# Two-layer attention kernel: key slots by halves of the 128 rows, products on 64 rows in pairs, value sums two steps at a time

### What is the reference?

```
scores = q @ k.T * scale            # 256 own queries x 1024 keys
w      = softmax(scores, axis=-1)   # exp(scores - max), divided by its sum
out    = w @ v
```

### Which lines change?

A key slot now belongs to one head: its first 64 rows hold keys 0 to 511 and its last 64 rows keys 512 to 1,023; a query slot holds the same queries in both halves. Every score product and every half of a peak is a product on 64 rows. The scores of one bank read one half of the rows, those of the other bank the other half; between them stands the half of a peak that reads the other rows. The sums of two steps are issued one after the other behind every second step, with four buffers of exps. Of steps with two peaks three stay; the last peak is made in step 49, before in step 44. The slots are filled by 12 groups of products (10 before), some of them later; the DMAs of attention 1 load queries into both halves. Work beside the steps (output of attention 0, routing) moves to later steps, and `beside_the_end` is gone. The core of the diff:

```diff
-THREE_BANKS = 2 * 49
-UP_AT = (52, 54, 57, 60)
+THREE_BANKS = 2 * 55
+UP_AT = (54, 56, 58, 60)
...
-SLOTS = [("k", 0, 0), ("q", 0, 0), ("k", 1, 0), ("k", 0, 1), ("k", 1, 1),
-         ("q", 0, 1), ("k", 0, 2), ("k", 1, 2), ("k", 0, 3), ("k", 1, 3)]
-SLOTS_OF = [3, 10]
-FIRST_PAIRS = 5
...
-FILLS = (1, 1, 0, 1, 0, 1, 1, 2, 0, 0, 0, 0)
+FILLS = (1, 1, 0, 1, 0, 1, 0, 1, 1, 1, 1, 1)
 CONV_AT = {2: ("keys", 0), 4: ("keys", 1), 7: ("values", 0), 9: ("values", 1), 10: ("queries", 0)}
-TWO_PEAKS = (0, 1, 3, 7, 12, 17, 22, 27)
+TWO_PEAKS = (0, 1, 3)
 TURN_AFTER, TURN_BEFORE = 3, 4
+KEEP_AFTER = 2
...
-        kslot = [sb(f"kslot{a}", [P, PAIRS, SEQ], BF16) for a in range(2)]
+        kslot = [sb(f"kslot{a}", [P, HEADS, BLK], BF16) for a in range(2)]
...
+        def m_row(a):
+
+            return HD if a else MROW
+
+        def rows_of(a, half, extra=PARTS):
+
+            return slice(HALF * half, HALF * half + m_row(a) + extra)
+
+        def half_of(s, par):
+
+            return s // BT ^ par
+
+        def key_tile(s, par):
+
+            return BT * half_of(s, par) + s % BT
...
+        def sums_bank(g):
+
+            return ps[:, 6 if g in (1, 3) else 7, 0:OWN]
...
-                return qk2[:, step % 2, at:at + width]
+                return (qk2, qk)[step % 4 // 2][:, step % 2, at:at + width]
...
-            beside = {36: (lambda: heads_out(0),), 45: (expert_norm,), 47: (expert_normed,), 49: (keep_out1,),
-                      51: (route_start,), 53: (route_probs, lambda: route_best(3, 4)),
-                      54: (lambda: route_best(5, 6), route_difference), 56: (route_gates,), 58: (keep_gates,),
-                      60: (expert_bias,)}
+            beside = {44: (lambda: heads_out(0),), 47: (expert_norm,), 49: (expert_normed,), 51: (keep_out1,),
+                      53: (route_start,), 55: (route_probs, lambda: route_best(3, 4)),
+                      56: (lambda: route_best(5, 6), route_difference), 58: (route_gates,), 59: (keep_gates,),
+                      61: (expert_bias,)}
...
-                            at = (part * FILLED + u) * P
-                            ins = mm(ps[:, bank, :], sel_k[:, at:at + P], k_parts[:, part, blk(s)], start=part == 0,
-                                     stop=part == PARTS - 1)
+                            at = (part * FILLED + n // 2) * P + n % 2 * HALF
+                            for side in range(2):
+                                ins = mm(ps[HALF * side:HALF * (side + 1), bank, :], sel_k[:, at:at + HALF],
+                                         k_parts[:, part, blk(side)], start=part == 0, stop=part == PARTS - 1)
...
+            def peak_half(n, bank, half):
+
+                _, a, _, h, qt = peak_of(n)
+                rows = rows_of(a, half, 0)
+                return mm(ps[:, bank + half, :], qslot[a][rows, h, tile(qt)], kslot[a][rows, h, :], start=True, stop=True)
...
-                for pair in range(GH // 2):
-                    h = GH * (g % GROUPS) + 2 * pair + par
-                    ins = mm(ps[:, score_bank(n), pair * OWN:(pair + 1) * OWN], kslot[a][:, h // 2, tile(s)],
-                             qslot[a][:, own_slot(h), :], start=True, stop=True)
+                rows = rows_of(a, half_of(s, par))
+                for m in range(GH // 2):
+                    h = GH * (g % GROUPS) + 2 * par + m
+                    ins = mm(ps[:, score_bank(n), m * OWN:(m + 1) * OWN], kslot[a][rows, h, tile(s % BT)],
+                             qslot[a][rows, h, :], start=True, stop=True)
...
-                if s == 0 and g:
-                    pe.wait_ge(S["o_kept"], g)
+                if s == 0 and g == 1:
+                    pe.wait_ge(S["bq_kept"], 1)
+                if s == 0 and g >= 2:
+                    pe.wait_ge(S["o_kept"], g if g > GROUPS else g - 1)
                 if s == 0 and g % GROUPS == 0:
                     pe.wait_ge(S["lv_kept" if a == 0 else "bv_kept"], 2)
                 pe.wait_ge(S["probs_done"], 2 * step + 2)
                 for i in range(GH):
-                    ins = mm(ps[VW * i:VW * (i + 1), 7, 0:OWN], va[a][:, s, GH * (g % GROUPS) + i, :],
-                             probs_of(a, step, (i % 2) * 2 * OWN + (i // 2) * OWN, OWN), start=s == 0, stop=s == KT - 1)
+                    ins = mm(sums_bank(g)[VW * i:VW * (i + 1), :], va[a][:, key_tile(s, i // 2), GH * (g % GROUPS) + i, :],
+                             probs_of(a, step, i * OWN, OWN), start=s == 0, stop=s == KT - 1)
...
-            for g in range(ALL_G):
-                for s in range(KT):
-                    t = KT * g + s
-                    ahead = divmod(t + 1, KT)
-                    first = 2 if t == 0 else 0
-                    for item in RING_STEPS[t][:first]:
-                        ring_work(*item)
-                    if ahead[0] < ALL_G:
-                        key_scores(*ahead, 0)
-                    for item in RING_STEPS[t][first:first + 1]:
-                        ring_work(*item)
-                    if ahead[0] < ALL_G:
-                        key_scores(*ahead, 1)
-                    for item in RING_STEPS[t][first + 1:]:
-                        ring_work(*item)
-                    sums(g, s)
-                    for step in beside.get(t, ()):
-                        step()
+            for t in range(KT * ALL_G):
+                g, s = divmod(t + 1, KT)
+                peak = RING_STEPS[t][0] if RING_STEPS[t] and RING_STEPS[t][0][0] == "peak" else None
+                if peak:
+                    bank = peak_start(peak[1])
+                if g < ALL_G:
+                    key_scores(g, s, 0)
+                if peak:
+                    peak_half(peak[1], bank, half_of(s, 1))
+                if g < ALL_G:
+                    key_scores(g, s, 1)
+                if peak:
+                    peak_half(peak[1], bank, half_of(s, 0)).then_inc(S["ring_full"], 1)
+                for item in RING_STEPS[t][1 if peak else 0:]:
+                    ring_work(*item)
+                if t and t % 2 == 0:
+                    for step in (t - 2, t - 1):
+                        sums(*divmod(step, KT))
+                for step in beside.get(t, ()):
+                    step()
+            for s in (KT - 2, KT - 1):
+                sums(ALL_G - 1, s)
...
-            for i in range(6):
-                beside_the_end(64 * (i % 2), MROW + PARTS, i % 2)
...
-                if 2 <= step:
-                    act.wait_ge(S["av_steps"], step - 1 if a == 0 else max(step - 3, min(step - 1, KT * GROUPS)))
+                if step >= 4:
+                    act.wait_ge(S["av_steps"], step - 3)
...
+                    if par == 1 and s == 1 and g > GROUPS:
+                        keep(g - 1)
...
-                    if s == KT - 1 and g < ALL_G - 1:
-                        keep(g)
+                    if s == KEEP_AFTER and 0 < g <= GROUPS:
+                        keep(g - 1)
...
-            def clear_queries():
-                pool.wait_ge(S["m2_ready"], 1 + BT)
-                g.memset(words(qslot[1]), 0.0).then_inc(S["slots_set"], 1)
...
-                    sp.dma_start(qslot[1][at, own_slot(h), :].rearrange("p (c t) -> p c t", t=HOWN), by_heads(qb_dram, h)
-                                 ).then_inc(slots_loaded[g], 16)
-                    sp.dma_start(kslot[1][at, h // 2, :].rearrange("p (c t) -> p c t", t=HT), by_heads(kb_dram, h)
-                                 ).then_inc(slots_loaded[g], 16)
+                    for side in range(2):
+                        at = slice(HALF * side, HALF * side + HD)
+                        sp.dma_start(qslot[1][at, h, :].rearrange("p (c t) -> p c t", t=HOWN), by_heads(qb_dram, h)
+                                     ).then_inc(slots_loaded[g], 16)
+                        sp.dma_start(kslot[1][at, h, :].rearrange("p (c t) -> p c t", t=HT),
+                                     by_heads(kb_dram, h)[:, side * chunks:(side + 1) * chunks, :]).then_inc(slots_loaded[g], 16)
...
-                elif g == 3:
-                    load_conv(2)
-                    load_conv(3)
+                elif g in (3, 4):
+                    load_conv(g - 1)
```

More of the change, by code:

```diff
@@ L56 @@
 FIRST_SLOTS = 3
-SLOTS = [("k", 0, 0), ("q", 0, 0), ("k", 1, 0), ("k", 0, 1), ("k", 1, 1),
-         ("q", 0, 1), ("k", 0, 2), ("k", 1, 2), ("k", 0, 3), ("k", 1, 3)]
-SLOTS_OF = [3, 10]
-FIRST_PAIRS = 5
+SLOTS = [("q", 0), ("k", 0), ("k", 1), ("q", 1), ("k", 2), ("k", 3), ("q", 2), ("k", 4), ("k", 5), ("q", 3), ("k", 6), ("k", 7)]
 FILLED = PAIRS // 2
+BY_PE = 2 * FILLED
+HALF = P // 2
 AHEAD = 11
-FILLS = (1, 1, 0, 1, 0, 1, 1, 2, 0, 0, 0, 0)
+FILLS = (1, 1, 0, 1, 0, 1, 0, 1, 1, 1, 1, 1)
 CONV_AT = {2: ("keys", 0), 4: ("keys", 1), 7: ("values", 0), 9: ("values", 1), 10: ("queries", 0)}
-TWO_PEAKS = (0, 1, 3, 7, 12, 17, 22, 27)
+TWO_PEAKS = (0, 1, 3)
 TURN_AFTER, TURN_BEFORE = 3, 4
+KEEP_AFTER = 2
 HEAD_SCALE = (1.0 / math.sqrt(HD), 1.0 / 2.828125)
@@ L290, in build @@
         m_rest = sb("m_rest", [P, 2 * GH])
```

(113 more changed lines are left out.)

2 lines of the change are left out of this document (1 added, 1 removed).

### Where does the old version spend its time?

The page is one execution under the profiler, slowest core; times in us unless marked ns, Lnnn a source line. Parts: engine busy times, 40 slices in busy tenths (PEclk is TensorE's granted clock), DMA queues, the critical chain, the costliest instruction groups (busy, mean ns, idle before and its releaser), DMA issues.

```text
span 299.7 us, 4767 instructions; the slowest of 8 cores (298.8 to 299.7 us)
## 1 busy us (share of the span) xinstructions
PE 283.4 (95%) x1752; PEld 160.9 (54%) x1752; DVE 192.4 (64%) x360; ACT 190.7 (64%) x353; POOL 57.7 (19%) x96
## 2 busy tenths in 40 slices
PE   7999999989999999899879999999999899989998
PEld 2455554537455556597635534343344444459994
DVE  3967994989605302336997798887889983514215
ACT  2489875776625537516476376676779699985442
POOL 0093060030003504101041838110110110000000
DMA  6993301000001000000126651029100000000000
GB/s 136 329 291 28 121 1 52 0 0 2 0 0 45 10 0 0 3 0 0 31 78 125 149 167 52 9 25 273 20 1 4 2 1 1 2 0 2 0 3 18
DMA packets 13495, 14.85 MB, mean 50 GB/s; under 512 B 5400, under 2 KB 10016, under 8 KB 13088
## 3 DMA queue, kind: packets, MB, share of 16 engines
q1 hardware_dynamic: 13472, 14.55, 18.6%
HBM read 13.06 MB, written 1.44 MB: 48 GB/s over the span
## 4 chain that ended last, share of the span: by engine, by line
PE 66%; DVE 18%; ACT 11%; issue 3%; DMA 1%; POOL 0%; ACTq 0%; DVEq 0%; POOLq 0%
PE ps L842 12%; DVE neg_m L672 8%; PE ps L1130 7%; PE ps L1152 6%; ACT qk L1581 6%; PE ps L1165 6%; PE ps L1227 5%; PE ps L832 5%; PE ps L1285 5%; PE ps L855 5%; PE ps L983 3%; PE ps L961 3%; PE ps L918 2%; PE ps L973 1%; DMA big<-in_L_attn_x 1%
## 5 line engine op out<-in xcount | busy, mean ns | idle before, releaser
L1581 ACT ACTIVATE qk<-ps 128x512 f32<-128x512 f32 (+1 forms) x128 | 73.5, 600 | 20.3 <-PE ps L1152 19.6
L672 DVE TENSOR_REDUCE neg_m<-ps 128x1 f32<-128x1024 f32 x64 | 76.0, 1221 | 11.0 <-PE ps L1130 10.6
L842 PE MATMUL ps<-we,wf 128*128 128x512 f32 x128 | 57.1, 594 | 0.0
L842 PEld LDWEIGHTS ps<-we,wf 128*128 128x128 f32 x128 | 23.5, 190 | 25.3 <-issue 24.9
L1329 ACT ACT_TABLE_LOAD x23 | 29.5, 1283 | 1.1 <-PEq L1917 0.7
L1152 PE MATMUL ps<-qslot,kslot 128*128 128x256 bf16 x128 | 24.4, 275 | 0.0
L1152 PE MATMUL ps<-qk,kslot 128*128 128x256 bf16 x128 | 23.0, 275 | 0.4
L1152 PEld LDWEIGHTS ps<-qslot,kslot 128*128 128x128 bf16 x128 | 10.1, 97 | 20.0 <-ACT qk L1581 9.9
L1130 PE MATMUL ps<-kslot,qslot 128*128 128x512 bf16 x64 | 19.1, 380 | 1.6 <-ACT kslot L1521 0.9
L1165 PE MATMUL ps<-qk,wf 128*32 128x256 f32 x256 | 20.5, 391 | 0.0
L1617 ACT ACTIVATE qk<-ps,cols 128x256 f32<-128x256 f32 x32 | 12.8, 473 | 11.8 <-PE ps L1227 11.7
(11 more groups left out here) (242 smaller groups left out, 451.2 us busy)
## 6 DMA issues: line engine op xcount, KB each, us to landing
we<-in_L_ffn_We SPq DMA_DIRECT2D x2, 1024.0 KB, 7.1
wf<-in_wf SPq DMA_DIRECT2D x1, 1280.0 KB, 17.5
rot<-in_rot SPq DMA_DIRECT2D x1, 1024.0 KB, 12.2
wf<-in_wf SPq DMA_DIRECT2D x1, 1024.0 KB, 14.9
w<-in_w SPq DMA_DIRECT2D x1, 960.0 KB, 9.6
kp_dram<-big SPq DMA_DIRECT2D x12, 64.0 KB
kslot<-kp_dram SPq DMA_DIRECT2D x2, 384.0 KB, 5.7
w<-in_w SPq DMA_DIRECT2D x1, 580.0 KB, 19.1
```

Of the source, the lines that this page charges most:

```text
L672: v.tensor_reduce(neg_m[:, g % 2, at:at + 1], pair, AX.X, ALU.max, negate=True).then_inc(S["ring_free"], 1)
L842: ins = mm(ps[:, bank, :], wf[:, at:at + P], src[:, blk(fc)], start=fc == 0, stop=fc == FC - 1)
L1581: fn(probs_of(a, step, par * 2 * OWN, 2 * OWN), ps[:, score_bank(n), :], ACT.Exp, scale=HEAD_SCALE[a]).then_inc(S["probs_done"], 1)
```

### What were the times without the change?

| what | before |
|---|---|
| median time | 301.48 us |
| the profiled execution: time, span of its slowest core | 301.5 us, 299.7 us |
| PE busy (TensorE) | 283.4 us, 95% |
| DVE busy (VectorE) | 192.4 us, 64% |
| ACT busy (ScalarE) | 190.7 us, 64% |
| exps (L1581), 128 instructions | 73.5 us, 600 ns each; 20.3 us idle before them, 19.6 of it until PE L1152 |
| row maxima (L672), 64 instructions | 76.0 us, 1221 ns each; 11.0 us idle before them, 10.6 of it until PE L1130 |
| score products (L1152), 256 instructions | first at 169.5 us, last at 264.9 us |

### Faster or slower?

Run time went up by 14.3%.

The changed kernel takes 344.76 us (343.92 to 345.42), the kernel before 301.6 us in the same comparison: a ratio of 1.143, 95% interval 1.139 to 1.146. The change makes the kernel 43 us slower. Some executions have one die, or single cores, at a lower granted clock and take longer; ratios and ranges are of executions without that.

A forecast was written before the change was run, and what follows sets the result against it. Exps and two score banks were to bound attention 0, VectorE attention 1. Plus 1.1, minus 2.1, plus 0.8, plus 0.5, minus 1.5 (steadier peaks, group ends), minus 0.3 (end): minus 1.5, 300.0 us, range 293.5 to 304.0.

The forecast's parts named there:

- TensorE's saved time becomes idle time: Attention 0: products wait for exps in two score banks, so cheaper peaks bring no gain, 1.58 us a step on 1.54.
- The forecast's own way to a slower kernel: Attention 1: peak's second half waits for second exp, 1.35 us a step; late slots cost 1.5 us; 303.5 us in all.
- all products overlap: Products on two halves of the rows overlap, so a peak beside its scores costs TensorE 0 to 0.2 us, not 0.43.
- the pace at full clock: Attention 0: two steps take 3.1 to 3.25 us; attention 1: 1.22 to 1.3 us a step, set by VectorE.
- One sum: Attention 0: 32 steps at 1.58 us instead of 1.54 were put at 1.1 us more.
- the start: Slots filled up to the last start item delay the steps: plus 0.5 us.
- Fewer steps with two peaks: Attention 0: five fewer steps with two peaks save 5 x 0.43 = 2.1 us; attention 1 takes these peaks, plus 0.8.

### Why was the prediction wrong?

The forecast was 300.0 us, in a range of 293.5 to 304.0; the measured time is 344.8.

**Main cause.** TensorE runs at 1.2 GHz instead of 2.4 GHz for most of the two attentions: on the slowest core the granted clock is 0.50 from about 176 to 200 us and from 214 to beyond 310 us, where it was 1.00 everywhere before. The first fall follows pauses at the start of the steps (TensorE busy for 0.57 us of 172 to 174). The second and long one has no such pause ahead of it; it comes because the products of the new layout use few rows of the array (48 and 51, then 8 and 11, of 128). Three comparisons show this. With the kernel before left in its order and only the products of its second attention put on 8 and 11 rows, the clock went from 1.00 to 0.50 in that attention with TensorE busy for 10 of 10 us, and the kernel took 319.7 us instead of 301.5 (seven of the cores 317 to 318 instead of 299). With all score and peak products of the changed kernel widened to 64 rows by zeros, which also gives them one tile shape, it took 325.6 us instead of 344.8, with a mean clock of 0.905 to 0.931 by core instead of 0.821 to 0.837. And with extra products added to the 64-row kernel the clock rose to 0.957 to 0.980 and the time fell to 321.7 us although there was more to do.

**The step that failed: "TensorE's saved time becomes idle time".** The forecast said that a peak beside its scores costs TensorE 0 to 0.2 us instead of 0.43, that ScalarE and two score banks set the pace, and that the freed time is idle and costs nothing. All prices were taken at the clock of the kernel before, and nothing asked whether that clock would be granted to an array that does so much less. It was not: at half clock two steps of attention 0 took 4.28 us instead of 2.95. The forecast's own way to a slower kernel, VectorE and ScalarE holding each other up for 303.5 us, is not what happened either.

**A second step that failed: all products overlap.** The forecast priced every peak as if it ran beside its scores. From step 18 on, for 13 steps, peaks of attention 1 (8 rows) stand between scores of attention 0 (51 rows). The trace shows no overlap between these shapes and 0.11 us more for each product. Two steps took 6.16 us in that stretch, 1.88 more than the 4.28 at the same half clock with one shape; for 13 steps this is 12 us, an estimate. Attention 0 grew by 21.6 us in all.

**Right in mechanism, off in size: the pace at full clock.** For attention 0 the forecast had 3.1 to 3.25 us for two steps, with ScalarE waiting behind two sums in a row. Measured at full clock: 2.95 us, with ScalarE idle for 0.65. The sums of two steps took 1.00 us up to the next scores instead of 1.1. That the halves overlap was right where both have one shape (0.01 us between two starts). For attention 1 it had 1.22 to 1.3 us a step; the 64-row kernel took 2.47 and 2.73 us for two steps at full clock (1.24 and 1.37), the changed kernel 57.9 us for 32 steps (1.81) at half clock. One sum was off by 0.2 us: 32 steps at 1.58 instead of 1.54 are 1.3 us more, not 1.1.

**Mis-sized: the start.** Slots filled late were put at 0.5 us; on the slowest core the first score product came 3.2 us later.

**Missed: the late maxima.** Fewer steps with two peaks were counted as a saving of 2.1 us in attention 0. With them gone, the last peak is made in step 49 and no longer in step 44; the root for the norm ahead of the routing stands on GpSimd behind the last split of maxima, and TensorE waited 3.1 us for it in the changed kernel (3.7 in the 64-row kernel with extra products). With the five steps with two peaks put back into that last kernel, this wait was gone and it took 318.6 us instead of 321.7.

**What stays open.** Rows and extra products together gave back 23 of the 43 us. By the estimate above 12 of the 23 are the mixed tile shapes, which the widening also took away, and the rest is the clock; no run changed the shapes at the same number of rows. With the clock mostly up 20 us remain on the slowest core and 11 on the core with the best clock. They lie in attention 1 (10.9 us on that core), in the start, and in maxima that come late by DMA on some cores; a part may be the extra products' own cost. No run separates these fully. What the sums in a row are worth was not settled either: with extra products both orders took 2.95 us for two steps.

### What carries over to other kernels?

Before packing products on few rows side by side, ask what the granted clock rests on: an array that kept full clock with products on 128 rows lost half of it here when they read 8 to 51, and then the sums, which still read 128 rows, took almost twice the time as well (16 of them 1.93 us instead of 1.07). Zeros in unused rows can be cheaper than no rows: 325.6 us with them, 344.8 without. And keep products of one tile shape together: 8-row between 51-row products gave up the overlap and paid for each change, 6.16 us for two steps instead of 4.28.

### What did the runs show of the hardware?

- Half clock with TensorE busy all the time: 10.00 of 10 us at 0.50 (220 to 240 us, changed kernel), and 7.57 of 10 us at 1.00 twenty microseconds earlier. The Trainium skill, "TensorE: Matmul & The Clock Gate", HAM oscillation, puts the rule as having no long gaps between products. Gaps did stand ahead of some falls here (PE busy for 0.57 us of 172 to 174, clock at 0.50 soon after 176), but not ahead of all: in the kernel before with its second attention on 8 and 11 rows PE was busy for 3.81 of the 4 us from 226 to 230, in which the clock fell, and for all of 240 to 250 at 0.50.
- The same page of the Trainium skill, Part 1, says that activity releases the throttle. The runs agree, and they show that the rows of a product count as well. At 230 to 240 us 64-row products had the clock at 1.00 with 7.42 us busy, 8- and 51-row products at 0.50 with 10.00.
- The 8-row products were no shorter for having few rows: 0.54 us for 512 columns at half clock, as those on 51 rows.
- Tile shape follows the rows: 48-row products started 0.01 us beside 51-row ones, 8-row products did not overlap with 51-row ones but did with 11-row ones.
- Cores that run the same program part ways: in the 64-row kernel with extra products their spans went from 310.5 to 320.2 us. From 215 to 220 us the shortest had PE busy for 4.71 us and kept its clock; the longest, whose maxima came late by DMA, had 0.25 us and was at 0.50 behind it.
